# Quantising the down projection's input wholly on ScalarE, in a Perceiver layer on one core

**Trace summary.** How to read it: one execution, slowest core, us unless ns; L and a number is a source line. 1 busy time by engine, 2 the same in 40 slices (tenths; PEclk the granted TensorE clock), 3 DMA queues, 4 the chain that set the end, 5 groups by cost and what they waited for, 6 DMA issues and landing times. The chain is left out here.

```text
span 578.6 us, 7162 instructions
## 1 busy us (share of the span) xinstructions
PE 508.9 (88%) x2778; PEld 408.1 (71%) x2778; DVE 391.6 (68%) x540; ACT 278.6 (48%) x433; POOL 179.6 (31%) x144
## 2 busy tenths in 40 slices
PE   7999898789888997988889779899889898689976
PEld 6888777678767886876668668788767666256663
DVE  5463458767756568586658788722657769999972
ACT  2381454355564442556442426324678753434533
POOL 5900313133113332320333200202455501586430
PEclk8999999999889999898998889999989999999979
DMA  8942012332222213231420231000000000000000
GB/s 282 337 146 73 2 72 74 145 146 97 96 97 74 73 74 145 89 130 72 145 74 34 74 138 46 1 0 1 1 2 0 1 1 1 0 2 18 2 19 36
DMA packets 13949, 40.79 MB, mean 70 GB/s; under 512 B 1888, under 2 KB 2016, under 8 KB 11360
## 3 DMA queue, kind: packets, MB, share of 16 engines
q1 hardware_dynamic: 12768, 40.32, 19.3%
q0 software_dynamic: 1152, 0.07, 0.1%
HBM read 39.34 MB, written 1.05 MB: 70 GB/s over the span
## 5 line engine op out<-in xcount | busy, mean ns | idle before, releaser
L513 POOL TENSOR_TENSOR arena<-stage,arena 128x2048 fp32r<-128x2048 f32 x16 | 75.1, 4695 | 230.9 <-ACT arena L925 230.9
L572 PE MATMUL ps<-arena 128*128 128x512 f32 (+1 forms) x432 | 102.9, 396 | 0.6 <-ACT probs L930 0.6
L589 PE MATMUL ps<-arena 128*128 128x512 f32 x408 | 98.6, 398 | 3.1 <-DVE arena L1235 3.1
L572 PEld LDWEIGHTS ps<-arena 128*128 128x128 f32 x432 | 80.7, 198 | 16.5 <-ACT probs L930 0.8
L589 PEld LDWEIGHTS ps<-arena 128*128 128x128 f32 x408 | 76.6, 191 | 18.6 <-DVE arena L1235 3.2
L323 PE MATMUL ps<-arena 128*128 128x512 f32 x336 | 78.0, 391 | 1.7 <-DVE arena L374 1.7
L323 PEld LDWEIGHTS ps<-arena 128*128 128x128 f32 x336 | 62.6, 188 | 14.9 <-issue 1.4
L374 DVE TENSOR_TENSOR arena<-ps,arena 128x512 fp32r<-128x512 f32 x64 | 40.9, 683 | 47.2 <-ACT arena L366 47.2
L930 ACT ACTIVATE probs<-ps,mbias 128x512 f32<-128x512 f32 (+1 forms) x36 | 23.6, 661 | 98.5 <-DVE mbias L1279 92.5
L1215 DVE TENSOR_TENSOR arena<-ps,arena 128x1024 fp32r<-128x1024 f32 x32 | 37.7, 1220 | 37.8 <-ACT arena L939 37.8
L366 ACT CAST arena<-ps 128x512 fp32r<-128x512 f32 x64 | 34.2, 605 | 59.8 <-PE ps L323 40.2
(11 more groups left out here) (144 smaller groups left out, 830.6 us busy)
## 6 DMA issues: line engine op xcount, KB each, us to landing
stage<-in_ctx SPq DMA_DIRECT2D x16, 1024.0 KB, 4.8
wst<-in_L_ffn_w_gate SPq DMA_DIRECT2D x4, 1024.0 KB, 6.1
wst<-in_L_ffn_w_up SPq DMA_DIRECT2D x4, 1024.0 KB, 5.3
wst<-in_L_ffn_w_down SPq DMA_DIRECT2D x4, 1024.0 KB, 4.8
x_sb<-in_x SPq DMA_DIRECT2D x4, 256.0 KB, 3.3
wst<-in_L_xattn_wq SPq DMA_DIRECT2D x1, 1024.0 KB, 8.1
wst<-in_L_xattn_wk SPq DMA_DIRECT2D x1, 1024.0 KB, 10.4
wst<-in_L_xattn_wv SPq DMA_DIRECT2D x1, 1024.0 KB, 12.8
```

The source lines that it names most:

```text
L513: nc.gpsimd.tensor_tensor(vbuf[par][1], stage[:, par, :, :], raw(vbuf[par][0]), ALU.subtract)\
L572: last = nc.tensor.matmul(S[:, q, 0:n], qT[u][:, c, b * L + q * P:b * L + (q + 1) * P], keys[v][:, c, :], start=(c == 0 and j == 0), stop= ...
L589: last = nc.tensor.matmul(PV[:, q, :], pT[u][:, p0 + t, q * P:(q + 1) * P], vals[v][:, t0 + t, :], start=(t == 0 and j == 0), stop=(t == k ...
```

**Starting point.**

| | before |
|---|---|
| time, median of 3 | 580.28 us |
| span of the profiled execution | 578.6 us |
| TensorE (PE) busy | 508.9 us, 88% |
| VectorE (DVE) busy | 391.6 us, 68% |
| ScalarE (ACT) busy | 278.6 us, 48% |
| GpSimd (POOL) busy | 179.6 us, 31% |
| VectorE busy, 503 to 519 us | 15.79 of 16.00 us |
| TensorE busy, 519 to 536 us | 16.07 of 17.00 us |
| ScalarE busy, 519 to 536 us | 8.24 of 17.00 us |

**Computes.**

```python
def act_quant(x):                       # per token, 8 bits
    scale = 128 / clip(max(abs(x), -1), 1e-5)
    return clip(round(x * scale), -128, 127) / scale

def h_bitlinear(x, w):                  # fwht: Walsh-Hadamard transform over 2048
    return einsum('bsh,oh->bso', act_quant(fwht(x)), weight_quant(w))

gate = bitlinear(x, w_gate)             # 512 -> 2048
up = bitlinear(x, w_up)
intermediate = silu(gate) * up
return h_bitlinear(intermediate, w_down)   # 2048 -> 512
```

**Change tried.** ScalarE rounds `-z * scale` instead of `z * scale`. A second ScalarE instruction, Relu with bias 127 less the rounding constant, gives `127 - round(z * scale)` with nothing under zero, which is the clip. After the transposition, the copy to `zT` becomes an Identity with scale -1 and bias 127, which gives the clipped value back. VectorE's `z_quantise` is gone, and two small constants are set at the start of the kernel.

```diff
+        topc = sb("topc", [P, 2], fp32)
...
+            def below_top(t, h):
+                act.wait_ge(z_rnd, 2 * t + h + 1)
+                if t:
+                    act.wait_ge(zT_full, 2 * t)
+                cols = slice(h * FF // 2, (h + 1) * FF // 2)
+                nc.scalar.activation(zq[:, cols], zr[:, cols], ACT.Relu, bias=topc[:, 0:1]).then_inc(z_ready, 1)
+
             def z_out(t, h):
                 act.wait_ge(zT_full, 2 * t + h + 1)
                 if t:
                     act.wait_ge(dn_full, t)
-                nc.scalar.copy(zT[:, 8 * h:8 * h + 8, :].rearrange("p i n -> p (i n)"), bank_b16(z_bank(t, h))).then_inc(zT_done, 1)
+                nc.scalar.activation(zT[:, 8 * h:8 * h + 8, :].rearrange("p i n -> p (i n)"), bank_b16(z_bank(t, h)), ACT.Identity,
+                                     scale=-1.0, bias=topc[:, 1:2]).then_inc(zT_done, 1)
...
                 if t:
                     scale_round(t - 1, 0)
                     scale_round(t - 1, 1)
+                    below_top(t - 1, 0)
+                    below_top(t - 1, 1)
                 if t + 1 == T4:
                     transform_in(t, (2, 3))
...
             for h in range(2):
                 scale_round(T4 - 1, h)
             for h in range(2):
+                below_top(T4 - 1, h)
+            for h in range(2):
                 z_out(T4 - 1, h)
...
+                    nc.vector.memset(topc[:, 0:1], QB - 1 - ROUND).then_inc(inits, 1)
+                    nc.vector.memset(topc[:, 1:2], QB - 1).then_inc(inits, 1)
...
-                nc.vector.tensor_scalar(zmax[:, 2, t:t + 1], zmax[:, 2, t:t + 1], zmax[:, 3, t:t + 1], QB, ALU.mult, ALU.mult)\
+                nc.vector.tensor_scalar(zmax[:, 2, t:t + 1], zmax[:, 2, t:t + 1], zmax[:, 3, t:t + 1], -QB, ALU.mult, ALU.mult)\
...
-            def z_quantise(t, h):
-                dve.wait_ge(z_rnd, 2 * t + h + 1)
-                if t:
-                    dve.wait_ge(zT_full, 2 * t)
-                cols = slice(h * FF // 2, (h + 1) * FF // 2)
-                nc.vector.tensor_scalar(zq[:, cols], zr[:, cols], ROUND, QB - 1, ALU.subtract, ALU.min).then_inc(z_ready, 1)
...
                     gate_times_up(t + 1, 0)
                     sums(t, 2)
-                if t:
-                    z_quantise(t - 1, 0)
-                    z_quantise(t - 1, 1)
                 if t + 1 < T4:
                     gate_times_up(t + 1, 1)
...
             finish(T4 - 2)
-            for h in range(2):
-                z_quantise(T4 - 1, h)
             finish(T4 - 1)
```

More of the change, by code:

```diff
@@ L1174, in _ @@
                     nc.vector.memset(rndc[:, :], ROUND).then_inc(inits, 1)
+                    nc.vector.memset(topc[:, 0:1], QB - 1 - ROUND).then_inc(inits, 1)
+                    nc.vector.memset(topc[:, 1:2], QB - 1).then_inc(inits, 1)
                     nc.vector.memset(acc[:, :, :], 0.0).then_inc(inits, 1)
-            dve.wait_ge(inits, 7)
+            dve.wait_ge(inits, 9)
             def thresholds(n):
```

**Estimate beforehand.** VectorE and TensorE were taken to set the pace in turns, with ScalarE half idle but in order. The terms 2.0 + 2.5 + 1.5 + 0.3 gave 6.3 us, less a little, for 586.2 us, range 583.6 to 588.2.

**Effect.** Run time went up by 0.81%.

The changed kernel takes 585.18 us (median of 16 runs, 582.36 to 588.95), the kernel before 580.31 us (median of 16 runs, 577.93 to 584.92). The ratio is 1.0081, with a 95% interval of 1.0059 to 1.0103: on 580.3 us that is 4.7 us slower, with 3.4 to 6.0 as the interval. The profiled executions differ by more, 585.7 us against 578.6 us of span. The recorded ratio isn't the quotient of the medians, and the difference of the medians can lie up to 1.4 us from it; in every comparison it lies inside the interval. Each experiment is the median of 10 runs, against 31 or 19 of the kernel before.

What follows compares the result with a forecast made beforehand.

Steps and rivals of the forecast that it cites:

- all four terms: Slowdown by tile, first to fourth: 2.0, 2.5, 1.5 and 0.3 us, 6.3 us together.
- ScalarE's in-order list: On half-idle ScalarE, two Relus stand ahead of the Silus VectorE's next products need; first-tile product 1.6 us late.
- The first two tiles: First tile: TensorE about 2.0 us behind; second: VectorE never idle, nothing absorbs the delay, about 2.5 us.
- the last Silu: In the first tile, the longer copies hold it back too, so VectorE falls about 2.4 us behind.
- the longer copies: Copies to zT carry a bias, about 0.1 us longer each; they add 0.3 us in the fourth tile.
- The third tile: Relus stand ahead of the copies that the last transform's second half reads, making it 1.5 us late.
- The fourth tile: Relus fit ahead of its transpositions and its clip was hidden too; the longer copies add 0.3 us.
- The strongest other side: Silus have unseen slack, VectorE's 2.6 us return fully, half a microsecond lost in tail: 578.2 us; faster by over 0.2%: 0.04.

**Why the prediction was right.**

**The main cause.** The slowdown comes from where the new work stands in ScalarE's list. Each pair of Relus takes 2.18 us ahead of the Silus that VectorE's next products wait for, and VectorE, until then never idle ahead of those products, waits for them. Put into the kernel before, with VectorE's clips kept and with nothing reading their result, the same Relus made it 5.6 us slower (3.7 to 7.6); the whole change made it 4.7 us slower (3.4 to 6.0). In both, VectorE's second product in the first tile came 4.98 us after its first, and 3.69 us without the Relus. By the profiles, the Relus that nothing waits for lengthened this part of the kernel by 4.4 us, and the whole change by 4.9 us with the low clock at 544 us left out. With the Silus and the last gate and up product ahead of the Relus, which were as long as ever, the second tile, in which VectorE was full, took 17.95 us, against 18.05 before and 17.83 with neither clip nor Relu. That order isn't free elsewhere: the first tile took 18.42 us against 17.54, and the kernel was still 2.1 us slower (0.0 to 4.1).

**Direction and size.** The forecast was 586.2 us, 5.9 us over the 580.3 before, from a sum of 6.3 us. The measured 585.18 us is 4.7 us more by the ratio. The mechanism held; all four terms were too large against the profile, by 0.2 to 0.6 us each.

**ScalarE's in-order list.** The step was that ScalarE's half idle share gives no room, because its list is in order and the Relus stand ahead of the Silus. It held. ScalarE was busy for 8.24 of 17.00 us, and yet 2.18 us of new work there gave VectorE idle times of 2.42 and 2.70 us. Against the kernel before, the product in the first tile is 1.29 us late, not the 1.6 us predicted: a pair of Relus took 2.18 us and not 2.30, the Relus began 0.1 us before the roundings had ended, and the Silus 0.1 us before the Relus had. In the second tile the product is 1.56 us late (4.97 against 3.41 us behind the first). "ScalarE/VectorE/GpSimdE queues are strict FIFO", says the Trainium skill, PSUM — Partial Sum Buffer, "Engine vs sequencer instructions"; the timelines here agree, with the Silus starting at 523.68 us, 0.1 us before the Relus end.

**The first two tiles.** Their terms were 2.0 and 2.5 us. In the traces they are 1.66 us (19.20 against 17.54 from product to product) and 1.92 us (19.97 at full clock against 18.05 from tile 3's first product to tile 2's first maximum). Both were over-sized at the last Silu, which I had late by all of the Relus and the longer copies, 2.4 us. The two Silus ahead of it were late by 2.1 us in both tiles. In the first tile ScalarE had also been idle for 0.42 us just ahead of the copies, which the trace of before shows in brackets, and that idle time took up a part; in the second it had been idle for 0.14 us there. So the last Silu started 7.40 us behind the first product instead of 5.69 in the first tile, 1.7 us later, and 7.40 instead of 5.42 in the second, 2.0 us later (in a profile without the low clock). VectorE's last product of the tile ended 1.63 and 1.91 us later, and the stretches grew by nearly the same. I had let VectorE fall 2.4 us behind in the first tile and TensorE only 2.0; nothing was absorbed on the way from one to the other.

**The third tile.** The step was that the copies for the last transform's second half come behind the Relus and make it 1.5 us late. The stretch grew by 1.23 us in the profile, but the reason is not so plain. The kernel before ran part of this transform at TensorE's lower clock (granted 0.86 over it), and the changed one more (0.67). With the Relus moved behind the copies the stretch stayed long, 10.59 us at a granted 0.63. The order shows in two other places. In the kernel before with Relus that nothing waits for, the transform's second half waited 0.84 us for the copies and the stretch grew by 1.20 us, at a granted 0.87. With TensorE kept busy ahead of the transform, and the clock at 1.00, there was a gap of 1.53 us with the Relus ahead, none with them behind, and 10.26 against 8.46 us. That the gap at full clock is the predicted 1.5 us is partly luck. I had halved the transform's 4.41 us and let the first half end near 561.0, but some 1.2 us of that half ran at the lower clock, and VectorE's maximum, which waits for it, starts only at 561.49:

```profile
561.49 1.23 DVE L1434 TENSOR_REDUCE zhalf<-ps 128x1 f32<-128x1024 f32 x1 [0.98 <-PE ps L851]
```

By that row the copies, ready near 562.5, would have been some 1.0 us late, which is nearer to the 0.84 us. In the changed kernel's own profile the low clock hides the wait by making the first half longer still. The times of the two kernels with TensorE kept busy, 1.0068 (1.0036 to 1.0099) and 1.0073 (1.0044 to 1.0101) of before, don't tell the orders apart, and how much of the 4.7 us is the tail's stays open.

**The fourth tile.** The Relus fit ahead of the transpositions, and VectorE's clip had been hidden too: that held but for 0.13 us, by which this part is shorter with the clip left out (11.99 against 12.12 us). The longer copies were to add 0.3 us in the tail; from the last maximum to the last addition the kernel grew by 0.08 us (12.20 against 12.12). A copy with a bias took 1.12 us and not 1.02, and of each of two pairs only the first stands on the path: 0.2 us, less the 0.13 us of the clip.

**What VectorE's clips were worth.** The strongest other side was that their 2.6 us come back in full. Without clip and Relus, the kernel was 1.8 us faster (0.1 to 3.5), and the two tiles in which VectorE is full gained 0.8 us together for 2.6 us of work, because its second product then waited 0.35 and 0.63 us for its Silu. So there was little to win in those tiles even had ScalarE's part been free.

**The sum.** 1.66, 1.92, 1.23 and 0.08 us are 4.9 us, beside the measured 4.7. They come from one profile each, and the 1.23 us depends on where the low clock fell, so that the closeness is in part luck. The two profiled executions differ by 7.1 us: 1.3 us more is a low clock at 544 us, which three other profiles of the same instructions did not have, and 0.9 us was there ahead of the change's first moved instruction.

**What to carry to other kernels.**

Where an engine works through an ordered list, its idle share doesn't say whether it can take more work. Ask what stands behind the new instruction in its list and who waits for that. Work taken off a full engine is worth only what its next input allows: look at when the instruction that feeds it ends. An instruction nobody waits for, put where the new work would go, prices the place by itself.

**What the runs showed of the hardware.**

A Relu of 128x1024 f32 from SBUF into bf16 took 1.14 us on ScalarE, and VectorE's clip of the same data 0.69 us. By the Trainium skill, ScalarE: Activation LUTs, "What ACT_TABLE_LOAD costs", such an instruction with a bias operand takes about 280 ns and 0.833 ns for each element, which I work out as an estimate of 1.13 us; the trace agrees. The Relu brought no table load: both kernels have three. The same page, "Table sets: the hidden batching unit", has relu in every set.

Of the six kernels profiled without products of ones in the tail, TensorE waited about 3.85 us for the last sums in five, and 2.62 us in the sixth. In all six the granted clock fell to 0.50, the 1.2 GHz level, between 1.8 us before and 1.4 us after the end of that wait, and in five it was still low when the last transform began. With 16 products of ones in the wait it stayed at 1.00, with the last Relus ahead of the copies and behind them, but their times were within the intervals of those without. The transform took 3.81 us where the low stretch had ended ahead of it, and 4.41, 5.62, 5.74 and 5.94 us, without a gap, where it hadn't. One profile had such a stretch at 544 us, without an idle time like that ahead of it, and two had one between 500 and 510 us. Runs of the kernel before differ by up to 7 us, more than the whole effect here, so a single profile must be read by stretches and clock.
